# Attention scores from q and k in 32 bits: one matmul for each half of the heads in place of three 16-bit ones

## The diff under test

q and k stay in 32 bits when they are copied out of PSUM, and the scores of a half are one 32-bit matmul. The tiles of low halves, the two VectorE operations that wrote them, and their semaphores are gone; what waited for the low halves waits for ScalarE's copy. The two mask matmuls of each half stay 16-bit.

```diff
-        kc = sb("kc", [P, DC, 2, SK], F16)
-        kblk = sb("kblk", [P, 2, DC, 2, UW], F16)
-        q_hi = sb("q_hi", [P, 2, DC, S], F16)
-        q_lo = sb("q_lo", [P, 2, DC, S], F16)
+        kc = sb("kc", [P, DC, SK])
+        kblk = sb("kblk", [P, 2, DC, UW])
+        q32 = sb("q32", [P, 2, DC, S])
...
-                    sp.wait_ge(k_lo_done, s.n + 1)
+                    sp.wait_ge(k32_done, s.n + 1)
...
-                        sp.dma_start(kblk[DH * h:DH * h + DH, s.par, :, :, SK * h:SK * h + SK],
-                                     kc[DH * h:DH * h + DH, :, :, :]).then_inc(k_spread[s.par], 16)
+                        sp.dma_start(kblk[DH * h:DH * h + DH, s.par, :, SK * h:SK * h + SK],
+                                     kc[DH * h:DH * h + DH, :, :]).then_inc(k_spread[s.par], 16)
...
-                    act.activation(kc[:, :, 0, :], ps_a[:, 0:DC * SK].rearrange("p (c k) -> p c k", c=DC), ACT.Copy,
-                                   scale=1.0 / WS).then_inc(k_hi_done, 1)
+                    act.activation(kc[:, :, :].rearrange("p c k -> p (c k)"), ps_a[:, 0:DC * SK], ACT.Copy,
+                                   scale=1.0 / WS).then_inc(k32_done, 1)
...
-                    act.activation(q_hi[:, a.par, :, :].rearrange("p c s -> p (c s)"), ps_b[:, :], ACT.Copy,
-                                   scale=1.0 / WS).then_inc(q_hi_done, 1)
+                    act.activation(q32[:, a.par, :, :].rearrange("p c s -> p (c s)"), ps_b[:, :], ACT.Copy,
+                                   scale=1.0 / WS).then_inc(q32_done, 1)
...
-                    pe.wait_ge(q_lo_done, b.n + 1)
+                    pe.wait_ge(q32_done, b.n + 1)
...
-                qh, ql = (q[:, b.par, c, P * t:P * t + P] for q in (q_hi, q_lo))
...
-                    kh, kl = (kblk[:, b.par, c, m, HB * SK * n:HB * SK * (n + 1)] for m in range(2))
-                    three(o, qh, ql, kh, kl, True, False)
+                    pe.matmul(o, q32[:, b.par, c, P * t:P * t + P], kblk[:, b.par, c, HB * SK * n:HB * SK * (n + 1)], start=True, stop=False)
...
                     if a.exists():
-                        pe.wait_ge(q_lo_done, a.n + 1)
+                        pe.wait_ge(q32_done, a.n + 1)
...
                 if a.exists():
-                    pe.wait_ge(k_lo_done, a.n + 1)
+                    pe.wait_ge(k32_done, a.n + 1)
...
-                if a.exists():
-                    dve.wait_ge(k_hi_done, a.n + 1)
-                    dve.scalar_tensor_tensor(kc[:, :, 1, :], ps_a[:, 0:DC * SK].rearrange("p (c k) -> p c k", c=DC), 1.0 / WS,
-                                             kc[:, :, 0, :], ALU.mult, ALU.subtract).then_inc(k_lo_done, 1)
...
-                if a.exists():
-                    dve.wait_ge(q_hi_done, a.n + 1)
-                    dve.scalar_tensor_tensor(q_lo[:, a.par, :, :].rearrange("p c s -> p (c s)"), ps_b[:, :], 1.0 / WS,
-                                             q_hi[:, a.par, :, :].rearrange("p c s -> p (c s)"), ALU.mult, ALU.subtract).then_inc(q_lo_done, 1)
```

More of the change, by code:

```diff
@@ L258, in moe_kernel @@
         xnT_done, xnT_hi_done, xnT_lo_done = sem("xnT_done"), sem("xnT_hi_done"), sem("xnT_lo_done")
-        k_done, k_hi_done, k_lo_done = sem("k_done"), sem("k_hi_done"), sem("k_lo_done")
-        q_done, q_hi_done, q_lo_done = sem("q_done"), sem("q_hi_done"), sem("q_lo_done")
+        k_done, k32_done = sem("k_done"), sem("k32_done")
+        q_done, q32_done = sem("q_done"), sem("q32_done")
         v_done, v32_done, v_hi_done, v_lo_done = sem("v_done"), sem("v32_done"), sem("v_hi_done"), sem("v_lo_done")
@@ L415, in _ @@
         def _(pool):
-            pool.memset(kblk[:, :, :, :, :], 0.0).then_inc(zeroed, 1)
+            pool.memset(kblk[:, :, :, :], 0.0).then_inc(zeroed, 1)
             pool.memset(pg[:, :, UW:UP], 0.0).then_inc(zeroed, 1)
```

## What the kernel has to compute

```python
q = _split_heads(query @ wq_k + wq_b, H)
k = _split_heads(key_in @ wk_k + wk_b, H)
v = _split_heads(value @ wv_k + wv_b, H)
logits = jnp.einsum('bhqd,bhkd->bhqk', q, k) / jnp.sqrt(jnp.asarray(dh, q.dtype))
neg = (1.0 - mask.astype(q.dtype)) * -1000000000.0
logits = logits + neg[:, None, :, :]
attn = jax.nn.softmax(logits, axis=-1)
attn = attn * group_prob[:, None, :, :]
out = jnp.einsum('bhqk,bhkd->bhqd', attn, v)
...
x = x + _L0_xattn_ref(_layernorm(x, axis=-1), ctx_1024, ctx_1024, ...)
x = x + _L0_ffn_ref(_layernorm(x, axis=-1), ...)
```

## Baseline

| | before |
|---|---|
| time, median of 3 runs | 3069.91 us (3067.73 to 3070.47) |
| profiled execution: its time, its span | 3068.59 us, 3066.8 us |
| TensorE matmuls busy | 2785.5 us (91%) |
| VectorE busy | 2222.7 us (72%) |
| ScalarE busy | 1785.0 us (58%) |
| GpSimd busy | 1534.5 us (50%) |
| 700 to 1200 us, in the attention part: TensorE, VectorE, ScalarE, GpSimd busy | 436.12, 458.06, 412.86, 352.08 us of 500 |
| 1400 to 3066 us, experts: TensorE, VectorE busy | 1646.17, 1032.82 us of 1666 |

### Its profile

How to read it: one execution, slowest core, us unless ns; L and a number is a source line. 1 busy time by engine, 2 the same in 40 slices (tenths; PEclk the granted TensorE clock), 3 DMA queues, 4 the chain that set the end, 5 groups by cost and what they waited for, 6 DMA issues and landing times.

```text
span 3066.8 us, 81947 instructions
## 1 busy us (share of the span) xinstructions
PE 2785.5 (91%) x27586; PEld 2134.6 (70%) x27586; DVE 2222.7 (72%) x5655; ACT 1785.0 (58%) x4419; POOL 1534.5 (50%) x1931
## 2 busy tenths in 40 slices
PE   4778888888888888858999999999999999999998
PEld 3567777777777777745777767676767676767776
DVE  4679999999999999965666666656565656666664
ACT  3568888888888888853444444444444444444443
POOL 2356666767766667762343434342434343333433
PEclk8899999999999999989999999999999999999999
DMA  7862222222222222215353535353535344443533
GB/s 271 284 217 85 85 79 85 77 78 75 79 78 75 71 73 70 69 50 111 71 119 69 119 67 121 65 118 69 107 81 105 83 94 95 84 105 74 115 70 43
DMA packets 427428, 297.75 MB, mean 97 GB/s; under 512 B 265814, under 2 KB 366456, under 8 KB 427364
## 3 DMA queue, kind: packets, MB, share of 16 engines
q1 hardware_dynamic: 347412, 186.07, 22.8%
q0 software_dynamic: 57856, 67.12, 12.7%
q10 hardware_dynamic: 22096, 43.75, 3.9%
HBM read 122.24 MB, written 134.74 MB: 84 GB/s over the span
## 4 chain that ended last, share of the span: by engine, by line
PE 62%; issue 12%; DVE 11%; ACT 5%; POOL 5%; SPq 2%; DMA 2%; DVEq 1%; ACTq 0%; POOLq 0%
PE ps_s L739 9%; PE ps_s L740 9%; PE ps_s L741 9%; PE ps_t L741 5%; PE ps_t L739 5%; PE ps_t L740 5%; DVE sb_pT_lo L1041 3%; ACT sb_ex L558 3%; PE ps_t L780 3%; PE ps_v L741 2%; PE ps_v L739 2%; PE ps_v L740 2%; PE ps_s L768 2%; SPq L383 2%; DVE sb_den L1023 2%
## 5 line engine op out<-in xcount | busy, mean ns | idle before, releaser
L686 ACT ACTIVATE sb_g<-ps_s,sb_b1e 128x512 f32<-128x512 f32 (+1 forms) x768 | 458.6, 601 | 364.3 <-PE ps_s L741 355.5
L523 POOL TENSOR_TENSOR sb_spare<-sb_spare 1x1 f32<-1x1 f32 x320 | 178.9, 559 | 981.0 <-ACT sb_y L696 980.9
L558 ACT ACTIVATE sb_ex<-ps_s,sb_mn 128x77 f32<-128x77 f32 x2048 | 467.8, 338 | 143.6 <-DVE sb_mn L1013 143.6
L739 PE MATMUL ps_s<-sb_xT,sb_w_hi 128*128 128x512 f16 (+1 forms) x1536 | 519.3, 338 | 29.7 <-DMA sb_xT<-slot_table 18.5
L524 POOL DMA_INDIRECT out_x<-sb_y,sb_toki x320 | 500.9, 1565 | 60.7 <-issue 60.7
L740 PE MATMUL ps_s<-sb_xT,sb_w_hi 128*128 128x512 f16 (+1 forms) x1536 | 517.8, 337 | 0.0
L741 PE MATMUL ps_s<-sb_xT,sb_w_lo 128*128 128x512 f16 (+1 forms) x1536 | 517.6, 337 | 0.0
L696 ACT ACTIVATE sb_y<-sb_z,sb_eww 128x256 f32<-128x256 f32 x320 | 162.5, 508 | 589.0 <-DVE sb_z L1249 589.0
L1238 DVE TENSOR_TENSOR sb_h_lo<-sb_g,sb_h_hi 128x512 f16<-128x512 f32 (+1 forms) x768 | 450.7, 587 | 26.4
L437 POOL TENSOR_TENSOR sb_pg<-sb_ex,sb_gp 128x616 f32<-128x616 f32 x256 | 355.4, 1388 | 225.9 <-DVE sb_idx L1198 183.2
L739 PE MATMUL ps_t<-sb_w_hi,sb_h_hi 128*128 128x256 f16 x1536 | 418.7, 273 | 0.0
(11 more groups left out here) (182 smaller groups left out, 7705.5 us busy)
## 6 DMA issues: line engine op xcount, KB each, us to landing
slot_table<-sb_h_lo ACTq DMA_DIRECT2D x20, 2072.0 KB, 10.7
sb_w1st<-in_w SPq DMA_DIRECT2D x32, 1024.0 KB, 5.7
sb_w2st<-in_w SPq DMA_DIRECT2D x32, 1024.0 KB, 5.8
sb_xin<-in_x SPq DMA_DIRECT2D x64, 256.0 KB
sb_res<-in_x SPq DMA_DIRECT2D x64, 256.0 KB, 3.1
out_x<-sb_x SPq DMA_DIRECT2D x64, 256.0 KB, 2.3
sb_kblk<-sb_kc SPq DMA_DIRECT2D x512, 9.6 KB, 1.9
out_x<-sb_y,sb_toki POOLq DMA_INDIRECT x320, 4.2
```

Source lines behind the costliest of these rows:

```text
L558: ins = act.activation(ex[:, j % 2, SK * h:SK * h + SK], ps_s[:, h // HB, SK * (h % HB):SK * (h % HB) + SK], ACT.Exp, bias=mn[:, j % 2, h: ...
L686: act.activation(g32[:, f % 2, 0:n], up_bank(f)[:, 0:n], ACT.Gelu, bias=b1e[:, par, f:f + 1], scale=1.0 / WS).then_inc(gelu_done, 1)
L739: pe.matmul(o, a_hi, b_hi, start=first, stop=False, skip_group_check=skip)
```

## Timing with the edit

The kernel now needs 1.9% more time.

| | before | after |
|---|---|---|
| median time | 3069.26 us | 3127.8 us (3125.91 to 3130.71, 4 runs) |
| ratio to before | | 1.019 (95% interval 1.0177 to 1.0203) |
| profiled execution, its span | 3066.8 us | 3124.0 us |
| attention, to the expert part's first transposing load | 1381.6 us | 1366.5 us |
| experts, from there to the end | 1685.2 us | 1757.5 us |

The kernel became slower by 58.5 us. The part that the change touches ends 15.1 us earlier; the part that it doesn't touch takes 72.3 us more. The boundary, at 1381.6 us before and so later than the 1340 us at which the scores end, is read from the first start of the transposing loads of the expert part, in the view of one tile's instructions: first of before, then of after (after the engine, operation and count come the duration in ns as minimum/median/maximum, then first and last start in us).

The account below looks back on a forecast made before the run. It took the chain of waits between engines in an attention step of about 19.8 us as the bound: -1.16 + 0.52 + 0.15, about -0.5 us a step, 62 times -31 us, giving 3038 us, range 2998 to 3095 us.

Parts of the forecast that it names:

- the change counts by what it does to the chain inside one step: Attention stage: waits pass between engines in a step of about 19.8 us; about 62 such steps stand in the kernel.
- The slower side: Scores' matmuls: with open weight reloads a half costs 0.76 us, the kernel about 3150 us; chance of slower 0.26.
- The price of one 32-bit product: Scores in attention: four passes at the 16-bit rate, 0.52 us a half against 0.39 us for three 16-bit matmuls.
- How much of it counts in a step: Attention step: of 1.05 us more matmul time, two of four units lie in the chain, +0.52 us; the others fill idle time.
- What the removed operations give: Attention step: without the rests of k and q, 0.96 us of TensorE idle time plus 0.2 us goes, 1.16 us.
- the part that is given back: Transposes of the routed rows: TensorE arrives before VectorE has their rest, which gives back 0.1 to 0.2 us a step.
- The sign of the attention part: Attention: faster by about 0.5 us a step, 62 times -31 us; chance of faster by over 0.2% 0.68.

## Afterwards

### Why the prediction was wrong

**The main cause is the place of TensorE's expert loop, which no step of the prediction looked at.** The step that failed is "the change counts by what it does to the chain inside one step" of attention: it put everything outside at nothing. But the change also made TensorE's program 192 instructions shorter ahead of the expert loop. At the new place the loop's code is loaded again at each of its 14 turns: the code queue carries 161 packets in place of 35, TensorE stands still for 3.3 us each time and then works at half its clock for about 3 us. In all this costs 70.4 us, shown in both directions: with 192 empty instructions inserted ahead of the loop the changed kernel took 3057.38 us in place of 3127.8 us, and with 64 of them the kernel before took 3142.35 us in place of 3068.25 us. With 96 the changed kernel took 3054.54 us, and with 256, which leads back to the bad place, 3137.56 us. Without this effect the change is a gain, but smaller than the 31 us forecast; why is told below.

- **The slower side was forecast for another reason.** The prediction named about 3150 us, should 32-bit products reload their weights openly and take 0.76 us for a half. They take 0.52 us. That this time came near the measured one is chance; its own terms, 3 us more and 1.16 us less in each of 62 steps, would also give some 3180 us and not 3150.
- **The price of one 32-bit product was right.** Forecast was 0.52 us for a half of four heads, as four passes; measured 0.52 us, as two pairs of weight load and matmul, against 0.39 us of the three 16-bit matmuls.
- **How much of it counts in a step was right too.** Two of the four units of a step were to count, +0.52 us, and the other two to fall into TensorE's idle time. Between the kernel before with its two VectorE operations left out and the changed kernel, a step grows from 18.97 to 19.51 us: the unit behind the waiting transposes of the probabilities adds 0.25 us, the next two together 0.25 us, the last 0.05 us. The last lies in the chain of waits after the change, but hardly lengthens it.
- **What the removed operations give was too large, by the part that is given back.** Forecast was 1.16 us a step, less 0.15 us given back. With the two operations alone left out a step went from 19.81 to 18.97 us: 1.32 us vanished in front of the transposes of the attention rows and of the probabilities, but 0.45 us came up in front of those of the routed rows, where TensorE now waits for their rest, which VectorE is still writing, and 0.04 us behind them. This step failed by its size: the wait was named, with 0.1 to 0.2 us. The whole kernel took 3018.19 us, 50.1 us less, or 0.81 us for each of 62 steps.
- **The sign of the attention part was right, its size not.** Forecast were -0.5 us a step and -31 us; the steady step became 0.3 us shorter, which over 62 steps is 18 us. In the changed kernel's own trace the attention part is 15.1 us shorter. With the bad place avoided the whole kernel gains 10.9 us (192 empty instructions, which themselves take some 2 us) or 13.9 us (96 of them, which take nothing that shows). Where the steps at both ends lose the few us between 18 and 15.1 was not followed.

The Trainium skill, Runtime: NRT & Kernel Launch, section Instruction fetch mechanics, gives TensorE room for 2048 instructions, refilled in blocks of 256 (16 KiB), puts the window at two such pages, and says that a taken branch to a page outside it waits for its loading. The traces agree on the block: 2.07 MB in 126 packets are 16.4 KB each. They agree that a turn can wait for loading, 3.3 us here. They don't agree on a window of two pages: the loop, 768 matmuls with a weight load each and some 70 other instructions, is 6.3 blocks, and at two places it turned 14 times with only 35 code packets in the whole execution; here the measurement decides. A room of eight blocks, in which this loop fits when it touches seven blocks but not when it touches eight, would explain why two places are fast and one slow, and nine packets a turn would be eight blocks and one fetched ahead. That reading is inferred, not shown, and the exact bounds of the bad places were not searched.

### What to carry to other kernels

When a change adds or removes instructions of an engine ahead of a long loop, compare the packets of the code queue before and after, and look in the waits for standstills "on issue" at the loop's turns, before the change itself is judged: here a gain of 11 to 14 us was measured as a loss of 58 us. Where there are standstills, empty instructions at a spot where the engine idles anyway move the loop (96 and 192 did, 256 did not); check by the packet count which number does it, and keep them within the idle time, as two waits, one instruction, took 0.11 us here. And when an operation is taken out of a chain, measure from start to start what the next wait gives back: the idle time of 0.28 us in the listing was 0.45 us of the step.

### What the runs showed of the hardware that had not been expected

- A loop of some 1606 instructions of TensorE (1536 of them matmuls and weight loads) turns 14 times with 35 code packets in the whole execution from one place, and with nine packets more at each turn from another; each turn then costs 3.3 us of standstill, here beside a load of 1 MB that keeps the DMA engines full.
- After a standstill of 3.3 to 3.5 us the granted clock fell: 0.58 over the next 4 us, where 512-column matmuls started 0.43 us apart (1.2 GHz) in place of 0.22 us (2.4 GHz), some 1.7 us more lost at each turn.
- A 32-bit matmul of 308 columns is issued as two pairs of weight load and matmul and takes 0.52 us; the 32-bit transposes of 128 columns are one pair each and start 0.116 us apart.
- Empty waits of TensorE are not free: 512 of them, 256 instructions, took 27.5 us and 384 took 20.7 us, some 0.054 us each, and put the first expert 9.15 us later where the idle time was 18.7 us.
